# Second attention: one transpose per map block over all partitions, outputs of 92 columns in two bursts, a new order on the engines

## The diff under test

- `turn` treats one pair at a time: for each sample one transpose of all 110 partitions of the map, with both heads beside each other in the output (46 partitions x 110 columns), in place of two 46 x 46 ones (one a transpose, one a matmul with the identity).
- `keep_turned` makes one copy for each pair (46 partitions x 736 elements); `aT` has four tiles, one for each pair in turn, in place of three for two pairs each.
- `values` makes 46 x 192 blocks without the zero padded halves, in two ring tiles of four samples; `keep_values` makes two copies in place of four.
- `outputs` runs in two bursts: pairs 0 to 3, then 4 and 5. Each matmul streams 92 columns, both heads of a pair, over 46 rows, and gives both heads' channels against both heads' maps.
- `keep_outputs` picks the right half with `half_mask`: a tensor_scalar and a scalar_tensor_tensor for each burst, in place of one copy each.
- The order of the ring, and the lists of TensorE, ScalarE and VectorE, are new. The second-pair keys (`keys2`) of a group stand behind its eight sets of maps, no longer between them.
- In the preparation, `v` is not zeroed any more, and the bias of the values comes with one transfer in place of two.

```diff
@@ attention1 @@
-            v = sb("v", [LP, GB, PAIRS, 2, HD])
+            v = sb("v", [N, GB, C])
...
-            aT = [sb(f"aT{t}", [LP, 2, GT]) for t in range(3)]
+            aT = [sb(f"aT{t}", [N, GB, 2, N]) for t in range(4)]
...
             number, count = {}, 0
             order = [("q", 0)] + [("k4", 0, n) for n in range(4)]
             for i in range(G):
-                order += [("k2", i, 0), ("k2", i, 1)] + ([("turn", i - 1, 1), ("turn", i - 1, 2)] if i else [])
                 more = i + 1 < G
-                order += [("k4", i + 1, 0), ("k4", i + 1, 1)] if more else []
-                order += [("out", i - 1)] if i else []
-                order += [("k4", i + 1, 2)] if more else []
+                if i:
+                    order += [("turn", i - 1, 2), ("turn", i - 1, 3), ("out", i - 1, 0), ("turn", i - 1, 4)]
+                order += [("k2", i, 0)]
+                order += [("turn", i - 1, 5)] if i else []
+                order += [("k2", i, 1)]
+                order += [("out", i - 1, 1)] if i else []
+                order += [("k4", i + 1, 0)] if more else []
                 order += [("back", i - 1)] if i else []
-                order += [("v", i)]
-                order += [("k4", i + 1, 3), ("q", i + 1)] if more else []
-                order += [("turn", i, 0)]
-            order += [("turn", G - 1, 1), ("turn", G - 1, 2), ("out", G - 1), ("back", G - 1)]
+                order += [("k4", i + 1, 1)] if more else []
+                order += [("turn", i, 0), ("v", i, 0), ("v", i, 1)]
+                order += [("k4", i + 1, 2), ("k4", i + 1, 3), ("q", i + 1)] if more else []
+                order += [("turn", i, 1)]
+            order += [("turn", G - 1, 2), ("turn", G - 1, 3), ("out", G - 1, 0), ("turn", G - 1, 4), ("turn", G - 1, 5),
+                      ("out", G - 1, 1), ("back", G - 1)]
...
-                def values(i):
-                    bank, done = free_slot("v", i)
-                    for b in range(GB):
+                def values(i, n):
+                    bank, done = free_slot("v", i, n)
+                    for b in range(4 * n, 4 * n + 4):
                         at = GT * i + N * b
                         for k in range(2):
                             r = CA + k
-                            for h in range(2):
-                                mm = pe.matmul(bank[64 * h:64 * h + N, b // 4, 96 * (b % 4):96 * (b % 4) + 96],
-                                               xT[k][0:r, at:at + N], wv[0:r, k, h, :, :], start=(k == 0), stop=(k == 1))
+                            mm = pe.matmul(bank[0:N, (b // 2) % 2, C * (b % 2):C * (b % 2) + C], xT[k][0:r, at:at + N], wv[0:r, k, :],
+                                           start=(k == 0), stop=(k == 1))
                     mm.then_inc(done, 1)
 
...
-                def turn(i, t):
-                    pe.wait_ge(amap_made, PAIRS * i + 2 * t + 2)
-                    bank, done = free_slot("turn", i, t)
-                    for j in range(2):
-                        a = amap[(PAIRS * i + 2 * t + j) % 4]
-                        for b in range(GB):
-                            pe.transpose(bank[0:N, j, N * b:N * b + N], a[0:N, b, :], self.ident[0:N, 0:N])
-                            mm = pe.matmul(bank[64:LP, j, N * b:N * b + N], a[64:LP, b, :], self.ident[64:LP, 64:LP], start=True, stop=True)
+                def turn(i, p):
+                    n = PAIRS * i + p
+                    pe.wait_ge(amap_made, n + 1)
+                    bank, done = free_slot("turn", i, p)
+                    for b in range(GB):
+                        at = 128 * (b % 4)
+                        mm = pe.transpose(bank[0:N, b // 4, at:at + LP], amap[n % 4][:, b, :], self.ident[0:LP, 0:LP])
                     mm.then_inc(done, 1)
 
-                def outputs(i):
-                    pe.wait_ge(aT_made, 3 * i + 3)
-                    pe.wait_ge(v_made, 4 * i + 4)
-                    bank, done = free_slot("out", i)
+                def outputs(i, m):
+                    pairs = range(4) if m == 0 else range(4, PAIRS)
+                    pe.wait_ge(aT_made, PAIRS * i + pairs[-1] + 1)
+                    pe.wait_ge(v_made, 2 * i + 2)
+                    bank, done = free_slot("out", i, m)
                     for b in range(GB):
-                        for p in range(PAIRS):
+                        for p in pairs:
                             at = 32 * (p % 4)
-                            mm = pe.matmul(bank[at:at + 32, p // 4, N * b:N * b + N], v[:, b, p, :, :],
-                                           aT[p // 2][:, p % 2, N * b:N * b + N], start=True, stop=True)
+                            mm = pe.matmul(bank[at:at + 32, b // 4, 128 * (b % 4):128 * (b % 4) + NN], v[:, b, 32 * p:32 * p + 32],
+                                           aT[(PAIRS * i + p) % 4][:, b, :, :], start=True, stop=True)
                     mm.then_inc(done, 1)
 
                 def turn_back(i):
-                    pe.wait_ge(oT_made, 2 * i + 2)
+                    pe.wait_ge(oT_step, 4 * i + 4)
...
                     four_pairs(i, 0)
-                    keys2(i, 0)
                     four_pairs(i, 1)
-                    four_pairs(i, 2)
-                    keys2(i, 1)
-                    four_pairs(i, 3)
-                    four_pairs(i, 4)
                     if i:
-                        turn(i - 1, 1)
+                        turn(i - 1, 2)
+                    for b in (2, 3, 4):
+                        four_pairs(i, b)
+                    if i:
+                        turn(i - 1, 3)
                     four_pairs(i, 5)
                     four_pairs(i, 6)
+                    if i:
+                        outputs(i - 1, 0)
                     four_pairs(i, 7)
-                    pe.wait_ge(k2_made, 2 * i + 2)
                     if i:
-                        turn(i - 1, 2)
-                    two_pairs(i, 0)
+                        turn(i - 1, 4)
+                    keys2(i, 0)
+                    if i:
+                        turn(i - 1, 5)
+                    keys2(i, 1)
+                    if i:
+                        outputs(i - 1, 1)
                     if more:
                         keys4(i + 1, 0)
-                    two_pairs(i, 1)
+                    pe.wait_ge(k2_made, 2 * i + 2)
+                    two_pairs(i, 0)
+                    if i:
+                        turn_back(i - 1)
                     if more:
                         keys4(i + 1, 1)
+                    two_pairs(i, 1)
+                    turn(i, 0)
                     two_pairs(i, 2)
-                    if i:
-                        outputs(i - 1)
+                    values(i, 0)
+                    values(i, 1)
                     if more:
                         keys4(i + 1, 2)
                     two_pairs(i, 3)
-                    if i:
-                        turn_back(i - 1)
-                    values(i)
                     if more:
                         keys4(i + 1, 3)
                         queries(i + 1)
-                    turn(i, 0)
-                turn(G - 1, 1)
-                turn(G - 1, 2)
-                outputs(G - 1)
+                    turn(i, 1)
+                for p in (2, 3):
+                    turn(G - 1, p)
+                outputs(G - 1, 0)
+                for p in (4, 5):
+                    turn(G - 1, p)
+                outputs(G - 1, 1)
                 turn_back(G - 1)
...
-                def keep_values(i):
-                    bank, release = full_slot("v", i)
-                    for m in range(2):
-                        for h in range(2):
-                            rows = slice(64 * h, 64 * h + N)
-                            act.activation(v[rows, 4 * m:4 * m + 4, :, h, :],
-                                           bank[rows, m, 0:384].rearrange("n (b p d) -> n b p d", b=4, d=HD), ACT.Copy).then_inc(v_made, 1)
-                    act.wait_ge(v_made, 4 * i + 4)
+                def keep_values(i, n):
+                    bank, release = full_slot("v", i, n)
+                    if i and n == 0:
+                        s, uses = slot("out", i - 1, 1)
+                        act.wait_ge(full[s], uses + 1)
+                    act.activation(v[:, 4 * n:4 * n + 4, :].rearrange("n (m b) c -> n m (b c)", m=2), bank[0:N, :, 0:2 * C], ACT.Copy)\
+                       .then_inc(v_made, 1)
+                    act.wait_ge(v_made, 2 * i + n + 1)
                     act.sem_inc(release, 1)
 
-                def keep_turned(i, t):
-                    bank, release = full_slot("turn", i, t)
-                    act.activation(aT[t][:, :, :], bank[0:LP, :, 0:GT], ACT.Copy).then_inc(aT_made, 1)
-                    act.wait_ge(aT_made, 3 * i + t + 1)
+                def keep_turned(i, p):
+                    n = PAIRS * i + p
+                    bank, release = full_slot("turn", i, p)
+                    if n >= 4:
```

(118 more changed lines are left out.)

## What the kernel has to compute

```python
def _L1_attn_ref(x, wq, bq, wk, bk, wv, bv, w1, b1, w2, b2, w3, b3, w4, b4):
    ...
    q = heads(x @ wq.T + bq)
    k = heads(x @ wk.T + bk)
    v = heads(x @ wv.T + bv)
    attn = jnp.einsum('qbld,kbtd->qkblt', q, k) / scale
    attn = attn.transpose(2, 0, 1, 3, 4).reshape(B, H * H, T, T)
    a = jax.nn.relu(gconv1x1(attn, w1, b1, H))
    a = gconv1x1(a, w2, b2, H)
    a = jax.nn.relu(gconv1x1(a, w3, b3, H))
    a = gconv1x1(a, w4, b4, H)
    ctx = jnp.einsum('bhlt,hbtd->blhd', a, v).reshape(B, T, E)
    return ctx
```

## Baseline

| | before |
|---|---|
| median of 3 runs | 1886.72 us |
| lowest to highest | 1872.94 to 1894.58 us |
| the profiled execution's own time | 1882.67 us |
| its span in the profile | 1880.9 us |
| PE busy | 1527.9 us (81%) |
| PE weight loads busy | 1167.9 us (62%) |
| DVE busy | 838.3 us (45%) |
| ACT busy | 649.4 us (35%) |
| mean granted TensorE clock | 0.762 |

### Its profile

How to read it: one execution, slowest core, us unless ns; L and a number is a source line. 1 busy time by engine, 2 the same in 40 slices (tenths; PEclk the granted TensorE clock), 3 DMA queues, 4 the chain that set the end, 5 groups by cost and what they waited for, 6 DMA issues and landing times. The chain is left out here.

```text
span 1880.9 us, 29346 instructions
## 1 busy us (share of the span) xinstructions
PE 1527.9 (81%) x10553; PEld 1167.9 (62%) x10554; DVE 838.3 (45%) x1842; ACT 649.4 (35%) x1111; POOL 205.2 (11%) x230
## 2 busy tenths in 40 slices
PE   7996999999861997489889899888986606999990
PEld 7995666666650997345545455554544606999990
DVE  5323454546451332507445563654646534333333
ACT  4432222223221221446454454555553203222220
POOL 2221000000004001400000000000000056000046
PEclk9997677759655999588667675876765557999995
DMA  9500000000061111100000000000000882111123
GB/s 227 136 24 13 1 0 0 0 0 0 1 168 53 35 39 45 41 1 1 1 1 1 1 1 0 1 1 1 1 1 1 216 277 70 41 40 40 40 82 99
DMA packets 71093, 79.92 MB, mean 42 GB/s; under 512 B 7265, under 2 KB 60195, under 8 KB 71012
## 3 DMA queue, kind: packets, MB, share of 16 engines
q1 hardware_dynamic: 64102, 65.28, 12.5%
q0 software_dynamic: 6912, 13.58, 2.4%
HBM read 49.04 MB, written 29.79 MB: 42 GB/s over the span
## 5 line engine op out<-in xcount | busy, mean ns | idle before, releaser
L1151 DVE SCALAR_TENSOR_TENSOR a_mid<-a_maps,a_conv_wide,a_mid 110x368 f32<-110x368 f32 x336 | 202.2, 602 | 11.9
L1813 PE MATMUL ffn_ps_y<-ffn_w,ffn_hidT 128*128 x948 | 167.8, 327 | 3.3 <-DVE ffn_hidT L1882 3.2
L1856 ACT ACTIVATE ffn_hid<-ffn_ps_hid 128x768 f32<-128x768 f32 x79 | 64.1, 811 | 303.7 <-PE ffn_ps_hid L1796 303.7
L1813 PEld LDWEIGHTS ffn_ps_y<-ffn_w,ffn_hidT 128*128 128x128 f32 x948 | 152.7, 190 | 4.0 <-issue 4.0
L947 PE MATMUL a_ps_ring<-ident,a_amap 46*46 46x46 f32 x768 | 138.0, 279 | 0.0
L220 PE MATMUL tok_ps_y<-tok_wT,tok_x_spread 96*128 96x192 f32 (+1 forms) x768 | 130.9, 330 | 0.0
L220 PEld LDWEIGHTS tok_ps_y<-tok_wT,tok_x_spread 96*128 96x128 f32 (+1 forms) x768 | 126.6, 189 | 0.0
L884 PE MATMUL a_ps_ring<-x_all,a_kmixT 96*128 96x368 f32 (+1 forms) x256 | 111.1, 589 | 15.5 <-DVE h_rows L1182 15.5
L1783 PE MATMUL ffn_ps_x_turned<-ident,ffn_x_tile 128*96 128x128 f32 x158 | 31.6, 282 | 109.0 <-DVE ffn_w_low L1897 107.1
L1082 ACT ACTIVATE a_fine<-a_mid,a_conv_wide 110x368 f32<-110x368 f32 x192 | 117.4, 684 | 5.9 <-ACT a_aT L1057 3.1
L1796 PE MATMUL ffn_ps_hid<-ffn_w_high,ffn_xt_low 96*128 (+1 forms) x316 | 117.2, 371 | 0.4 <-issue 0.3
(11 more groups left out here) (274 smaller groups left out, 2636.5 us busy)
## 6 DMA issues: line engine op xcount, KB each, us to landing
tok_x_chunk<-in_x SPq DMA_DIRECT2D x32, 517.5 KB, 8.0
ffn_x_tile<-ffn_sorted_x SPq DMA_DIRECT2D x79, 96.0 KB, 1.9
ffn_sorted_y<-ffn_y SPq DMA_DIRECT2D x79, 96.0 KB, 1.6
ffn_sorted_x<-zeros SPq DMA_DIRECT2D x1, 5088.0 KB, 18.6
ffn_sorted_y<-zeros SPq DMA_DIRECT2D x1, 5088.0 KB, 25.4
ffn_w<-in_L_ffn_W SPq DMA_DIRECT2D x2, 2304.0 KB
ffn_w<-in_L_ffn_W SPq DMA_DIRECT2D x8, 576.0 KB
ffn_sorted_x<-zeros SPq DMA_DIRECT2D x1, 2496.0 KB, 10.3
```

The costliest lines, as they stand in the source:

```text
L1151: ins = dve.scalar_tensor_tensor(out=mid[n % 2][:, :, :], in0=m, scalar=const(p, W2 + o), in1=mid[n % 2][:, :, :], op0=ALU.mult, op1=ALU.add)
L1813: mm = pe.matmul(psY[:, s, 0:C], hidT[:, q, :], w2[:, :, :, :].rearrange("p e q c -> p (e q c)")[:, bass.ds(e * (FC * C) + q * C, C)], sta ...
L1856: act.activation(hid[s][:, :].rearrange("p (a f) -> p a f", a=2), psH[s][:, :, 0:F // 2], func).then_inc(h_kept[s], 1)
```

## On the chip

The kernel now needs 3.1% less time.

| | before | after |
|---|---|---|
| median, same chip | 1885.58 us (4 runs, 1872.94 to 1894.58) | 1826.07 us (4 runs, 1816.47 to 1833.09) |
| ratio after to before | | 0.969, 95% interval 0.961 to 0.976 |
| profiled execution, span | 1880.9 us | 1827.9 us |
| PE busy | 1527.9 us | 1431.4 us |
| DVE / ACT busy | 838.3 / 649.4 us | 849.1 / 663.5 us |

A forecast was written before the change was run, and what follows sets the result against it. The prediction took TensorE to set the pace, partly by its clock, partly by waits for ScalarE and VectorE. Gains of 1.5 + 2.8 + 0.5 = 4.8 us a group, 38 over eight, gave 1887 - 38 = 1849, rounded to 1850 us; range 1802 to 1894.

The forecast's parts named there:

- The turn's saving: TensorE's turns of maps: 17.3 us a group before, an estimated 12.0 us with 48 wide transposes, so 5.3 us saved.
- The values and outputs: TensorE's added work a group: values from 2.87 to an estimated 5.5 us, outputs from 1.51 to an estimated 3.2 us.
- The new order: Order of TensorE's work: 2.8 us a group from the value product's ended wait, 0.5 us from the moved key products.
- The wait for the residual addition: TensorE's value product no longer waits behind VectorE's addition of the turned-back outputs: 2.8 us a group gained.
- The key products: Moved from between the maps into an unbroken stretch where the clock should be higher: half a microsecond a group gained.
- The way to the other side: Less filler between maps: TensorE waits 0.7 us longer for ScalarE per map set, clock stays low; about 1916 us; slower 0.16.
- The sum: Gains of 1.5 + 2.8 + 0.5 = 4.8 us a group, 38 us over eight groups, from 1887 to 1849 us.

## Review

### Why the prediction had the side and the range right, and its largest terms wrong

**The main cause.** The old turn of a pair alternated, sample by sample, a 46x46 transpose and a 46x46 fp32 matmul with the identity. In that sequence the next sample started only 0.36 us after the last, so a pair took 2.9 us at full clock. The new turn is eight transposes in a row, 0.92 us a pair. The turns of a steady group fell from 22.7 to 8.5 us of TensorE's time. Those 14.2 us, less 5.2 us more for values and outputs, make 9.0 of the 13.7 us by which TensorE's busy time of a group fell; the other 4.7 went with its mean clock, which rose from 0.71 to 0.79. That it is the alternation was shown in the old kernel: with the eight transposes of a pair first and then the eight matmuls, the same instructions, a pair took 1.26 us and the kernel 1781.8 us, a ratio of 0.947 (0.941 to 0.952), better than the whole change (1826.1 us, 0.969). With two 46x46 transposes a sample in the new kernel a pair took 0.51 us and the kernel 1833.5 us; with one of them a matmul again, alternating, it took 1981.1 us. So neither the wide transpose nor the lower count of instructions was needed. Changing between the two halves of the rows isn't the cause either, as the two transposes of a sample do that too. What the chip does between the two kinds of instruction wasn't measured further; that stays open.

**The turn's saving was the term mis-sized.** The prediction priced the new transpose at 0.25 us, from a 128-column transpose with 128 weight columns that started the next one 0.26 us later, and got 5.3 us a group. The new one has 46 weight columns and 110 moving ones, and took 0.92 / 8 = 0.12 us at full clock and 0.21 us at half. The old turn was priced at full clock throughout, 17.3 us, while two of its three parts, of two pairs each, ran at half clock: 22.7 us. The saving was 14.2 us. The prediction also took the 0.36 us of a sample as the price of three small instructions, and didn't ask why they never overlapped, though the values of the same kernel ran 64 instructions of 96 columns in 2.87 us, 0.045 us each.

**The values and outputs came out near the estimate.** Values: 2.87 to about 5.5 us predicted, 5.47 measured. Outputs: 1.51 to 3.2 predicted, 2.68 + 1.46 = 4.1 measured, as the first burst falls into the stretch at the lower clock (2.68 us there). ScalarE gained 1.7 us a group (2 predicted), VectorE 0.9 (1.2 predicted).

**The new order doesn't help, it costs.** The prediction gave it 3.3 of its 4.8 us a group. With the new instructions in the old order, and two more tiles for turned maps, the kernel took 1797.0 us, so the new order loses 22 to 29 us. It loses them by the clock: over six groups TensorE was idle for 85.4 us with the new order and 85.0 with the old one, but busy for 344.9 us at a mean clock of 0.79 against 321.6 us at 0.87. What in the order lowers the clock stays open. Three parts of that step:

- The wait for the residual addition was to go, 2.8 us a group. It only changed hands: the first turn of the next group now takes the ring place that the addition frees, and TensorE waited 13.3 / 6 = 2.2 us for it, after 15.5 / 6 = 2.6.
- The key products moved out from between the maps were to bring 0.5 us. With them put back the kernel took 1820.0 us against 1826.1, within the intervals, and a group took 71.6 against 71.7 us.
- Not foreseen at all: VectorE's copy of the first burst of outputs stands ahead of the last two convolutions of a group. VectorE waits 10.25 us for it in each group while the input of the next convolution is there, and the turn of that pair is late. With that one copy moved behind the convolutions the kernel took 1802.7 us, 18 us less by the ratios to the kernel before and 23 by the medians, 13.0 us of it idle time of TensorE.

**The way to the other side named a wait that grew, but not its cause.** It said that with less filler between the maps TensorE would wait longer for ScalarE, 5.6 us a group. The weight loads' wait for it did grow, from 68.5 to 82.0 us over six groups, and all idle time of TensorE from 54.4 to 85.4 us, 5.2 us a group. But the wait is 82.9 us with the new instructions in the old order, filler and all, and 84.3 us in the old kernel with only its turns grouped. So it grows with shorter turns, in any order: TensorE comes earlier to maps that ScalarE hasn't emptied. With the keys put back as filler it was 59.3 us, and the kernel as fast as without. Against 13.7 us less busy time the longer idle time couldn't turn the result.

**The sum.** Predicted 38 us, measured 59.5 us. The prediction gave the instructions 1.5 us a group, 12 us in all, where they bring 84 us in the old order, and the order 3.3 us a group, 26 us, where it loses 22 to 29. The two errors partly cancel, and that the time stayed within the range of 1802 to 1894 us was luck: without the new order's loss, at 1797.0 us, it would have lain below it.

### What to carry to other kernels

Look at the starts of consecutive TensorE instructions, not at the mean of one: where small ones start far apart (0.36 us a sample here, against 0.05 us for two transposes), ask what alternates, and try the same instructions grouped by kind before changing anything larger. Price a change of instructions and a change of order in separate runs; here the first hid a loss of the second of a quarter to a third of its size. In an in-order engine's list, a copy that waits for another engine belongs behind work whose input is already there.

### What the chip showed that wasn't expected

- Transposes and plain fp32 matmuls of 46 columns, alternating: 0.36 us a sample. The same ones grouped by kind: 1.26 / 8 = 0.16 us a sample. Two transposes on different rows of the array: started 0.00 us apart, 0.05 us a sample.
- The granted clock fell from 2.4 to 1.2 GHz while TensorE was busy without a gap, at the end of the first alternating turn, and the whole second one ran at the lower level. With shorter turns in the old order the mean clock over six groups rose from 0.71 to 0.84 (turn grouped) and 0.87 (wide transposes); in the new order it was 0.79.
- Two kernels with the same instructions and the same idle time of TensorE (85.4 and 85.0 us over six groups) differed by 23.7 us: the same work ran at a mean clock of 0.79 in one order and 0.87 in the other.
- With two short transposes a sample the turns took 4.2 us a group, less than the 8.5 us of the wide ones, yet the kernel wasn't faster (1833.5 against 1826.1 us): the mean clock of the six groups was 0.73 against 0.79, and TensorE's busy time 346.7 against 344.9 us.
